# The first normalisation moved beside the record items, and the empty items placed between full ones

### Which function is being tuned?

```python
h = x @ W.T
e = (h @ a_left.T)[src] + (h @ a_right.T)[dst]
e = where(e >= 0, e, 0.2 * e)
alpha = softmax of e over the edges of one dst
x = layernorm(x + segment_sum(h[src] * alpha, dst))
msg = concat([x[dst], edge_attr, edge_t], axis=1)      # 128 + 32 + 32
agg = segment_sum(msg, src)
x = layernorm(x + 0.5 * (agg @ Wm + bm) + x @ Wr + br)
```

### What does the change do?

The stage that normalised and projected is gone. Its work is done block by block inside the record stage, in steps that run from six items ahead of the first one: at step k, block k + 6 is added and summed, k + 5 squared, k + 4 normalised, k + 3 transposed, k + 2 projected, k + 1 and k split in parts. The bias is a one-row matmul into the same bank, and the addition is on VectorE. Items 0 to 50 are written out, the others stay in the loop. In setup the spare items are spread, one after each fifteen full ones until they are used up, by renumbering the items. The sum stage loads the block numbers of six items at a time, where it loaded one in each item.

```diff
--- before.py
+++ after.py
 KC = K + 2 * SLOTS
+LAG = 6
+REST = 16
+OUT = float(1 << KC.bit_length())
+WRITTEN = NB // (2 * SLOTS) * 2
+assert WRITTEN * SLOTS + DEPTH > NB
 TW = D + 3
...
-def rounds(eng, n, first, work):
-
-    with eng.Fori(0, n // 2) as pair:
+def rounds(eng, n, first, work, begin=0):
+
+    with eng.Fori(begin // 2, n // 2) as pair:
         i = pair * 2
         for c in range(first, first + 2 * SLOTS):
             work(i, c)
...
-                link(nc.vector.tensor_scalar(toti[:, a, :], tot[:, a, :], float(IT - 1), None, ALU.add))
+                link(nc.vector.tensor_scalar(toti[:, a, :], tot[:, a, :], 1.0 if a == DST else 0.0, float(IT - 1), ALU.max, ALU.add))
...
+                if a == DST:
+                    link(nc.vector.scalar_tensor_tensor(junk[:, 0:NB], tot[:, a, 1:NBP], 1.0, g.ident[:, 0:NB], ALU.mult, ALU.mult, accum_out=col[:, 4:5]))
+                    link(nc.vector.tensor_scalar(spare[:, :], itend[:, a, NB - 1:NB], -1.0, float(K), ALU.mult, ALU.add))
+                    link(nc.vector.tensor_copy(turn[:, :], g.iota[:, 0:KC + 1]))
+                    link(nc.vector.tensor_scalar(turn[:, :], turn[:, :], REST.bit_length() - 1, None, ALU.arith_shift_right))
+                    link(nc.vector.tensor_scalar(rests[:, :], turn[:, :], spare[:, 0:1], None, ALU.min))
+                    link(nc.vector.tensor_tensor(nth[:, :], rests[:, 1:KC + 1], rests[:, 0:KC], ALU.subtract))
+                    link(nc.vector.scalar_tensor_tensor(nth[:, :], nth[:, :], OUT, rests[:, 0:KC], ALU.mult, ALU.subtract))
+                    link(nc.vector.tensor_tensor(nth[:, :], nth[:, :], g.iota[:, 0:KC], ALU.add))
+                number = (nth, g.iota)[a]
+                nc.vector.tensor_scalar(past[:, a, :], number[:, 0:KC], col[:, 2 * a:2 * a + 1], None, ALU.is_ge).then_inc(s_col, 1)
...
-                    link(nc.vector.tensor_scalar(e0f[:, a, :], e0f[:, a, :], float(E), None, ALU.min))
-                    link(nc.vector.memset(has[:, :], 0.0))
-                    link(nc.vector.tensor_tensor(has[:, 0:KC - 1], e0f[:, a, 1:KC], e0f[:, a, 0:KC - 1], ALU.subtract))
+                    dve.wait_ge(s_end, 1)
+                    link(nc.vector.scalar_tensor_tensor(has[:, :], ps[2][0:1, 0:KC], tot[0:1, a, 0:1], e0f[:, a, :], ALU.add, ALU.subtract))
+                    link(nc.vector.tensor_scalar(has[:, :], has[:, :], 0.0, float(IT), ALU.max, ALU.min))
                     link(nc.vector.tensor_scalar(g.filled[:, :], has[:, :], float(P - 1), None, ALU.add))
...
-def norm_project_stage(nc, g):
...
+        def node(k, far):
+
+            return k + far if isinstance(k, int) and 0 <= k + far < NB else None
+
+        def with_nodes(eng, step):
+            for k in range(-LAG, WRITTEN * SLOTS + DEPTH):
+                step(0, k)
+            rounds(eng, LOOPS, DEPTH, step, WRITTEN)
+            for c in range(DEPTH, 2 * DEPTH):
+                step(LOOPS, c)
...
+                n = node(k, 4)
+                if n is not None:
+                    act.wait_ge(s_var, n + 1)
+                    nc.scalar.activation(st[:, 4, n:n + 1], st[:, 3, n:n + 1], ACT.Sqrt).then_inc(s_root, 1)
                 if item(i, c):
 
                     act.wait_ge(edge_in[c % SLOTS], after(i, c, 48))
@@ -850,13 +769,45 @@
                     act.wait_ge(edge_in[(c - 1) % SLOTS], after(i, c - 1, 48))
                     nc.scalar.activation(rec[:, (c - 1) % SLOTS, :, 0:D], ps_g[(c - 1) % 2][:, :].rearrange("p (j n) -> p j n", n=P),
                                          ACT.Copy).then_inc(s_rec, 1)
-
-            skewed(act, step)
+                n = node(k, 5)
+                if n is not None:
+                    act.wait_ge(s_mean, n + 1)
+                    at_least(act, s_sq, n)
+                    nc.scalar.activation(square[:, :], g.x[:, n, :], ACT.Square, bias=st[:, 1, n:n + 1], accum_out=st[:, 2, n:n + 1]).then_inc(s_sq, 1)
+                n = node(k, 1)
+                if n is not None:
+                    act.wait_ge(s_rest, n + 1)
+                    nc.scalar.activation(g.parts[:, n, 1, :], rest[:, n % 2, :], ACT.Copy).then_inc(s_b, 1)
+                n = node(k, 3)
+                if n is not None:
+                    act.wait_ge(s_turned, n + 1)
+                    at_least(act, s_y, n - 1)
+                    nc.scalar.activation(turned[:, n % 2, :], ps_f[n % 2][:, 0:P], ACT.Copy).then_inc(s_cp, 1)
+                n = node(k, 2)
+                if n is not None:
+                    act.wait_ge(s_y, n + 1)
+                    nc.scalar.activation(g.parts[:, n, 0, :], ps_y[n % 2][:, 0:D], ACT.Copy).then_inc(s_a, 1)
+
+            nc.scalar.activation(g.wmr[:, 0:D], g.wmr[:, 0:D], ACT.Copy, scale=0.5).then_inc(s_half, 1)
+            nc.scalar.activation(g.wm2[:, :], g.wm2[:, :], ACT.Copy, scale=0.5).then_inc(s_half, 1)
+            with_nodes(act, step)
...
+                n = node(k, 3)
+                if n is not None:
+                    pe.wait_ge(s_norm, n + 1)
+                    at_least(pe, s_cp, n - 1)
+                    nc.tensor.transpose(ps_f[n % 2][:, 0:P], g.x[:, n, :], g.ident[:, :]).then_inc(s_turned, 1)
+                n = node(k, 2)
+                if n is not None:
+                    pe.wait_ge(s_cp, n + 1)
+                    at_least(pe, s_rest, n - 1)
+                    at_least(pe, s_begun, n - 1)
+                    nc.tensor.matmul(ps_y[n % 2][:, 0:2 * D], turned[:, n % 2, :], g.wmr[:, :], start=True, stop=False)
+                    nc.tensor.matmul(ps_y[n % 2][:, D:2 * D], g.ones[0:1, :], g.brow[:, 2, :], start=False, stop=True).then_inc(s_y, 1)
...
+                if isinstance(k, int):
+                    pe.wait_ge(s_parts, min(k + 1, NB))
...
+                n = node(k, 0)
+                if n is not None:
+                    dve.wait_ge(s_b, n + 1)
+                    nc.vector.tensor_tensor(g.parts[:, n, 2, :], rest[:, n % 2, :], g.parts[:, n, 1, :], ALU.subtract).then_inc(s_parts, 1)
+                n = node(k, 1)
+                if n is not None:
+                    dve.wait_ge(s_a, n + 1)
+                    at_least(dve, s_parts, n - 1)
+                    nc.vector.tensor_tensor(rest[:, n % 2, :], ps_y[n % 2][:, 0:D], g.parts[:, n, 0, :], ALU.subtract).then_inc(s_rest, 1)
+                n = node(k, 4)
+                if n is not None:
+                    dve.wait_ge(s_sq, n + 1)
+                    nc.vector.tensor_scalar(st[:, 3, n:n + 1], st[:, 2, n:n + 1], 1.0 / D, EPS, ALU.mult, ALU.add).then_inc(s_var, 1)
...
+                n = node(k, 4)
+                if n is not None:
+                    dve.wait_ge(s_root, n + 1)
+                    nc.vector.reciprocal(st[:, 5, n:n + 1], st[:, 4, n:n + 1]).then_inc(s_rstd, 1)
+                n = node(k, 1)
+                if n is not None:
+                    nc.vector.tensor_tensor(g.sums[:, n, :], g.x[:, n, :], ps_y[n % 2][:, D:2 * D], ALU.add).then_inc(s_begun, 1)
+                n = node(k, 4)
+                if n is not None:
+                    dve.wait_ge(s_rstd, n + 1)
+                    nc.vector.tensor_scalar(g.x[:, n, :], g.x[:, n, :], st[:, 1, n:n + 1], st[:, 5, n:n + 1], ALU.add, ALU.mult).then_inc(s_norm, 1)
+                n = node(k, LAG)
+                if n is not None:
+                    nc.vector.scalar_tensor_tensor(g.x[:, n, :], g.acc[:, n, 0:D], den[:, 1, n:n + 1], g.x[:, n, :], ALU.mult, ALU.add,
+                                                   accum_out=st[:, 0, n:n + 1]).then_inc(s_new, 1)
+                    dve.wait_ge(s_new, n + 1)
+                    nc.vector.tensor_scalar(st[:, 1, n:n + 1], st[:, 0, n:n + 1], -1.0 / D, None, ALU.mult).then_inc(s_mean, 1)
+
+            nc.vector.tensor_scalar(den[:, 0, :], g.acc[:, 0:NB, SW - 1], 1e-38, None, ALU.max).then_inc(s_den, 1)
+            nc.vector.scalar_tensor_tensor(g.brow[:, 2, :], g.brow[:, 0, :], 0.5, g.brow[:, 1, :], ALU.mult, ALU.add).then_inc(s_row, 1)
+            dve.wait_ge(s_den, 1)
+            nc.vector.reciprocal(den[:, 1, :], den[:, 0, :]).then_inc(s_inv, 1)
+            dve.wait_ge(s_inv, 1)
+            with_nodes(dve, step)
...
+            named = {}
...
-                b = bass.ds(dve.value_load(g.bt[0:1, SRC, bass.ds(k - 2, 1)], min_val=0, max_val=NB), 1) if item(i, c - 2) else None
+                if isinstance(k, int) and k == 2 or c >= DEPTH and c % SLOTS == DEPTH:
+                    for ahead_by in range(1 if c < DEPTH else SLOTS):
+                        if item(i, c + ahead_by - 2):
+                            named[id(i), c + ahead_by] = dve.value_load(g.bt[0:1, SRC, bass.ds(k + ahead_by - 2, 1)], min_val=0, max_val=NB)
+                b = bass.ds(named.pop((id(i), c)), 1) if item(i, c - 2) else None
...
-        norm_project_stage(nc, g)
```

(87 more changed lines are left out.)

### Where does the old version spend its time?

The page is one execution under the profiler, slowest core; times in us unless marked ns, Lnnn a source line. Parts: engine busy times, 40 slices in busy tenths (PEclk is TensorE's granted clock), DMA queues, the critical chain, the costliest instruction groups (busy, mean ns, idle before and its releaser), DMA issues. The chain is left out here.

```text
span 5111.0 us, 148573 instructions
## 1 busy us (share of the span) xinstructions
PE 3485.2 (68%) x31371; PEld 3080.3 (60%) x31372; DVE 2837.5 (56%) x14426; ACT 2670.0 (52%) x6600; POOL 3186.5 (62%) x3306
## 2 busy tenths in 40 slices
PE   5667666676667667766666666666666666688886
PEld 4556656665656656655555555656566666576675
DVE  6666666666666666673444444444444444455556
ACT  3556555655555565653333333333333333487787
POOL 3777777777777777517777777777777777300000
PEclk7776667667676776776888787777777777799998
DMA  4222222222222222205555555655556565477675
GB/s 117 55 55 55 55 55 55 55 55 55 55 55 55 55 55 55 40 22 131 133 134 134 135 134 133 134 132 134 133 133 135 132 134 135 127 192 190 191 191 160
DMA packets 766500, 535.58 MB, mean 105 GB/s; under 512 B 553853, under 2 KB 567108, under 8 KB 766144
## 3 DMA queue, kind: packets, MB, share of 16 engines
q1 hardware_dynamic: 661376, 316.99, 30.8%
q0 software_dynamic: 104896, 216.58, 14.9%
HBM read 419.96 MB, written 115.07 MB: 105 GB/s over the span
## 5 line engine op out<-in xcount | busy, mean ns | idle before, releaser
L829 POOL DMA_INDIRECT records<-rec,to x1639 | 1605.8, 980 | 522.7 <-issue 442.6
L447 POOL DMA_INDIRECT rows<-node_table,meta x1639 | 1560.1, 952 | 501.0 <-issue 473.6
L883 PE MATMUL ps_g<-wm,feat 128*128 128x128 f32 x3624 | 1054.5, 383 | 0.0
L844 ACT ACTIVATE apart<-dsts,nid 128x512 bf16<-128x512 int32 x453 | 326.9, 722 | 1255.3 <-DMA feat<-feat_h 1255.2
L530 PE MATMUL ps_o<-rows,wgt 128*128 128x130 f32 x3624 | 779.8, 381 | 75.0 <-DVE wgt L621 70.6
L899 DVE TENSOR_SCALAR rel<-meta,b 128x4 f32<-128x4 int32 x453 | 121.5, 268 | 1231.7 <-DMA feat<-feat_h 1231.6
L882 PE MATMUL ps_g<-first,hot_t 128*128 x5436 | 771.7, 263 | 0.0
L883 PEld LDWEIGHTS ps_g<-wm,feat 128*128 128x128 f32 x3624 | 762.2, 260 | 0.0
L512 PE MATMUL ps_x<-identb,rows 128*128 128x128 bf16 x3624 | 390.9, 273 | 536.8 <-DMA rows<-node_table,meta 515.6
L530 PEld LDWEIGHTS ps_o<-rows,wgt 128*128 128x128 f32 x3624 | 668.6, 275 | 91.2 <-DVE wgt L621 87.2
L512 PEld LDWEIGHTS ps_x<-identb,rows 128*128 128x128 bf16 x3624 | 295.2, 124 | 622.5 <-DMA rows<-node_table,meta 596.8
(11 more groups left out here) (186 smaller groups left out, 5756.8 us busy)
## 6 DMA issues: line engine op xcount, KB each, us to landing
rec<-records SPq DMA_DIRECT2D x453, 258.0 KB, 2.9
dsts<-dst_h SPq DMA_DIRECT2D x453, 256.0 KB
feat<-feat_h SPq DMA_DIRECT2D x453, 128.0 KB
rows<-node_table,meta POOLq DMA_INDIRECT x1639
records<-rec,to POOLq DMA_INDIRECT x1639
meta<-meta_h SPq DMA_DIRECT2D x907, 4.0 KB
node_table<-second SPq DMA_DIRECT2D x1, 3275.0 KB, 20.3
xt_sb<-xt SPq DMA_DIRECT2D x1, 3200.0 KB, 12.7
```

Source lines behind the costliest of these rows:

```text
L447: pool.indirect_dma_start(out=rows[:, s, j, :], out_offset=None, in_=g.table_d, in_offset=bass.IndirectOffsetOnAxis(ap=meta[:, s, j, 0:1], ...
L829: pool.indirect_dma_start(out=g.rec_d, out_offset=bass.IndirectOffsetOnAxis(ap=to[:, s, j:j + 1], axis=0), in_=rec[:, s, j, :], in_offset= ...
L844: nc.scalar.activation(apart[:, :], dsts[:, c % SLOTS, :], ACT.Abs, bias=g.nid[:, bass.ds(k, 1)], scale=-1.0).then_inc(s_apart, 1)
L883: mm = nc.tensor.matmul(to_j, feat[:, s, j * P:(j + 1) * P], g.wm2[:, :], start=False, stop=True)
```

### What were the times without the change?

| | |
|---|---|
| median of 3 runs | 5117.33 us (5114.18 to 5117.67) |
| profiled execution | 5113.0 us, span 5111.0 us, mean granted clock 0.758 |
| busy, share of the span | PE 68%, PEld 60%, DVE 56%, ACT 52%, POOL 62% |
| first layer: gathers issued | 76.4 to 2134.8 us |
| record stage: scatters issued | 2294.9 to 4398.7 us |
| sum stage: first and last record load | 4447.0 and 5070.5 us |
| last gather before the first group's addition on GpSimd | 75.4 us idle |

### What was expected?

GpSimd's 1,639 indirect transfers were taken to set the pace in both edge stages, their spans staying. The terms, 45 + 35 - 5 + 62 - 40 + 10 = 107 us off 5117, gave 5010 us; range 4935 to 5065.

### Did it help?

The kernel now needs 2.0% more time.

The changed kernel takes 5218.52 us against 5115.76 us of the kernel before beside it: ratio 1.0203, 95% interval 1.0185 to 1.0221. It is slower by about 103 us, where 107 us less were forecast.

What follows compares the result with a forecast made beforehand.

Steps and rivals of the forecast that it cites:

- Six loads in a row cost about the same sum, so only about 10 us come off.: Sum stage, VectorE between `rel` and `hot`: grouping block number loads by six saves only about 10 us.
- The case that the six loads overlap: Sum stage: if the six block number loads overlap, the kernel comes nearer 4940 us; no chance of its own given.
- hand-overs of the node work at 8 us an item: First 49 items of the record stage: 185 us lost against 147 gained, about 5155 us; slower had chance 0.05.
- 40 us lost: First 49 items of the record stage: node work makes a step 5.1 us where GpSimd needs 4.3.
- The tails: Behind the last gather and the last scatter: spreading some 13 empty items saves 45 and 35 us.
- uneven slots: Both edge stages: spreading the empty items loses about 5 us of what it saves.
- The stage of its own: Normalising stage between the edge stages: 74 us, all exposed; about 12 us must stay ahead, so 62 us saved.
- the forecast's other terms: All terms but the sum stage's 10 us: 45 + 35 - 5 + 62 - 40.

### Why was the prediction wrong?

**The main cause: six loads of block numbers in a row on VectorE lengthen the sum stage by 231 us, from 630.4 to 861.1 us.** Put alone into the kernel before, they made it 4.7% slower (5365.5 us for 5125.36 beside it). With one load per item put back, the changed kernel took 5005.37 us, 0.9762 of the kernel before. Everything else in the change is a gain of 2.4%.

**The step that failed: "Six loads in a row cost about the same sum, so only about 10 us come off."** In the sum stage VectorE writes `rel` and then the one-hot matrices `hot` that TensorE's matmuls wait for, and the loads stand between the two. The step read 0.304 of each half microsecond there as the load. But the load already began under `rel`, which is 0.22 us long: a block number took 0.67 us from its load to `hot` before and takes 0.69 us in a row, where only the first load can run under `rel`. So VectorE's gaps ahead of `hot` did not shrink; they grew from 236.2 to 308.0 us, 72 us more. The larger part is what the step left out: small gaps and the same sum in one piece are not the same to the engine behind. A gap of 0.5 us left TensorE's clock at 0.99. In one of 4.1 us TensorE's backlog, the matmuls that it still had to do, lasted some 0.7 to 1.2 us, then it idled 3.5 to 4.1 us in each round. And it came back at the 1.2 GHz level for 3 to 6 us, so that VectorE waited another 120 us for sums. With unused matmuls to fill the stop, the clock stayed at 1.00 and the kernel took 5107.56 us, 0.9981; with the loads in rows of three, stops of 2.0 us, the mean clock was 0.99 and it took 5063.46 us, 0.9879. So about half of the 231 us is the clock and half the stops. The sign of this term was wrong, and it alone turned the result. The case that the six loads overlap and the kernel comes near 4940 us did not occur either.

**The one way to be slower that was named, hand-overs of the node work at 8 us an item, did not occur.** Items beside which a block was normalised were put at 5.1 us for 4.3 us of GpSimd's own, 40 us lost. From 2200 to 2430 us, when 51 items ran, three of them empty, GpSimd issued 178 scatters at 1.29 us each, and waited 7.3 us for records in all, never over 0.3 us at once. That is 4.8 us a full item. The kernel before issued 180 scatters in the 230 us from 2297 us, 4.7 us for as many scatters as a full item has: the 4.3 us were too low, the node work was hidden, and the term is near zero. (The 185 us that were put down for 8 us an item are 181, 49 times 3.7.) The scatters did take 20 us more from first to last, but spread over all of them: the mean scatter takes 991 for 980 ns, 18 us over 1,639. With only the six loads added to the kernel before they took 2108.8 us for 2103.8; why they are longer in the changed kernel stays open.

**The tails: right in kind, sizes near.** 45 and 35 us were put down for spreading the empty items. With one load per item, and the empty items spread against all at the end (5005.37 for 5075.55 us), they are worth 51 and 46 us. The 5 us put down as lost by uneven slots were too few: the gathers end 15 to 28 us later, up to 20 us of it in waits for edge numbers behind an empty item. The net gain is 70 us by the kernels' times, for 75 in the forecast.

**The stage of its own: 62 us forecast, 22 of them left with the 40 us above taken off.** In the changed kernel with one load per item and all empty items at the end again, which took 5075.55 us, the time from last gather to first scatter was 85.4 us for 160.1 in the kernel before, 75 us less; 50 us of it are left in the kernel's time.

Without the loads the forecast's other terms sum to 97 us. The kernel with one load per item gained 120 us.

### What carries over to other kernels?

Register loads stopped the engine in whose queue they stood, and a row of them should be no longer than the backlog of the engine behind it, which is read in the timeline as the time from the first engine's stop to the second's last instruction. Where that engine is TensorE, read the granted clock behind the stops as well: stops that left it idle 3.5 to 4.1 us cost here about twice, once as idle time and once by the matmuls that followed at the lower clock, while stops that left it idle 1.3 us cost little but the idle time. A small edit in a stage that the main change does not touch needs its own run.

### What was not expected of the hardware?

TensorE's lower clock shows mostly behind the idle time: in the changed kernel the granted clock read 1.00 from 4709 to 4712 us with no matmul, and 0.55 in the 3 us from 4712. In 31 of 74 stops it was down before work resumed, as from 4722.5 us in a stop that ended at 4723.7, and then it mostly stayed down longer, some 6 us for 3.4. Idle times of 3.5 to 4.1 us went with a mean clock of 0.80. With the loads in rows of three, idle times of 1.3 us mostly left it alone (0.99), but behind 8 of some 36 stops of 1.7 us it fell too.

A block number costs VectorE's queue 0.69 us when loads stand in a row (4.12 / 6), of which the load is 0.30 us; the register instructions and the assertion beside it add some 0.26 us (an estimate from their counts and median durations), and the rest lies between them. The Trainium skill ("Advanced Engine Details and Errata", section "Sequencer Loop") lets other engine instructions be read and queued while a control instruction executes. Here that did not help: the `hot` instructions behind the six loads, ready since `rel` had ended, started only when the last load was through.
